# Alternating the two heads of a unit in the product of attention weights and values

### What does this kernel compute?

```python
# x: (512, 128) per core, Wq, Wk, Wv, Wo: (128, 128)
q, k, v = (split_heads(x @ W.T) for W in (Wq, Wk, Wv))   # 16 heads, width 8
s = einsum('hqd,hkd->hqk', q, k) / sqrt(8)
s = where(causal, s, -inf)
a = softmax(s, axis=-1)
x = x + merge_heads(einsum('hqk,hkd->hqd', a, v)) @ Wo.T
```

### What was edited?

The loop over the key blocks becomes the outer one, the loop over the two heads the inner one. For four key blocks the order was A0 A1 A2 A3 B0 B1 B2 B3 and is now A0 B0 A1 B1 A2 B2 A3 B3. Operands, outputs, number of products and the semaphore behind the last one are as they were.

```diff
-                    for h in range(2):
-
-                        head = 2 * pair + h
-                        rows = slice(VALUE_ROWS * (head % 4), VALUE_ROWS * (head % 4) + VALUE_ROWS)
-                        for k in range(j + 1):
+                    for k in range(j + 1):
+                        for h in range(2):
+
+                            head = 2 * pair + h
+                            rows = slice(VALUE_ROWS * (head % 4), VALUE_ROWS * (head % 4) + VALUE_ROWS)
                             ins = eng.matmul(P[rows, 6 + j % 2, T * (head // 4):T * (head // 4) + T], c_v[:, k, head, :], c_pT[:, n % 2, h, T * k:T * k + T], start=k == 0, stop=k == j)
                     ins.then_inc(signals["mixed"], 1)
```

### What did one profiled run look like?

One profiled execution on the slowest core, in us unless ns is written; L12 is line 12 of the kernel. 1 busy time (PEld: TensorE's weight loads), 2 busy tenths in 40 slices (PEclk: granted clock), 3 DMA queues, 4 the chain that ended last, 5 costly groups with the idle time before them and its releaser, 6 DMA issues.

```text
span 875.1 us, 19196 instructions; the slowest of 8 cores (867.6 to 875.1 us)
## 1 busy us (share of the span) xinstructions
PE 542.8 (62%) x7840; PEld 410.3 (47%) x7852; DVE 583.7 (67%) x1411; ACT 388.8 (44%) x939; POOL 181.8 (21%) x201
## 2 busy tenths in 40 slices
PE   4899667775776568767758995531366555452511
PEld 2799435643562246635734674330365454441410
DVE  4996589959863697589665664687488133127786
ACT  2222256544550265356435663784053321121982
POOL 4462362023201431062110000000142202220000
PEclk9999667988796678989986998655577555555655
DMA  7430000000000000000000000000000000000000
GB/s 173 134 107 1 1 0 1 2 0 1 1 1 0 0 1 2 1 1 1 1 0 1 1 2 1 0 0 0 1 1 4 5 4 4 4 4 1 0 1 12
DMA packets 12606, 10.49 MB, mean 12 GB/s; under 512 B 6519, under 2 KB 11238, under 8 KB 12390
## 3 DMA queue, kind: packets, MB, share of 16 engines
q1 hardware_dynamic: 12518, 9.26, 4.0%
HBM read 9.00 MB, written 0.26 MB: 11 GB/s over the span
## 4 chain that ended last, share of the span: by engine, by line
PE 37%; DVE 32%; ACT 15%; issue 12%; POOL 1%; DMA 1%; SPq 0%; DVEq 0%; POOLq 0%; ACTq 0%
ACT arena L1472 7%; PE P L1739 6%; PE P L472 5%; PE P L1334 3%; ACT arena L742 3%; PE P L1719 3%; PE P L1320 3%; PE P L881 2%; DVE small L607 2%; DVE arena L602 2%; DVE arena L628 2%; DVE small L638 2%; DVE arena L601 1%; PE P L889 1%; DVE arena L613 1%
## 5 line engine op out<-in xcount | busy, mean ns | idle before, releaser
L1739 PE MATMUL P<-arena 32*32 32x17 f32 x3840 | 63.3, 207 | 47.1 <-issue 46.9
L1739 PEld LDWEIGHTS P<-arena 32*32 32x32 f32 x3840 | 58.7, 145 | 48.0 <-issue 47.9
L1428 DVE TENSOR_SCALAR_CACHE_REDUCE arena<-arena,route 1x512 f32<-1x512 f32 x90 | 66.0, 733 | 3.2
L1472 ACT ACTIVATE arena<-arena,phase_bias 1x512 f32<-1x512 f32 x98 | 60.9, 706 | 11.3 <-DVE arena L1423 11.2
L1682 ACT ACTIVATE arena<-P 128x136 f32<-128x136 f32 x60 | 17.3, 288 | 97.1 <-PE P L1739 97.1
L229 POOL TENSOR_TENSOR small<-small,minus_half 128x4 f32<-128x4 f32 x11 | 11.1, 1012 | 224.5 <-DVE small L940 216.2
L472 PE MATMUL P<-arena 128*128 128x128 f32 (+1 forms) x448 | 53.5, 277 | 5.0 <-issue 3.1
L472 PEld LDWEIGHTS P<-arena 128*128 128x128 f32 x448 | 51.7, 192 | 6.8 <-issue 4.7
L742 ACT ACTIVATE arena<-P,small 128x128 f32<-128x128 f32 x128 | 45.0, 382 | 5.4 <-DVE small L638 5.2
L1040 PE MATMUL P<-masks,arena 128*128 128x128 f32 x40 | 10.2, 403 | 56.4 <-DVE arena L979 29.6
L1250 ACT ACTIVATE arena<-P,small 128x128 f32<-128x128 f32 (+3 forms) x64 | 30.1, 524 | 19.8 <-DVE small L1177 19.8
(11 more groups left out here) (328 smaller groups left out, 1625.0 us busy)
## 6 DMA issues: line engine op xcount, KB each, us to landing
wqkv<-in_L_ffn_wqkv SPq DMA_DIRECT2D x1, 1536.0 KB
gwa<-in_gates_a SPq DMA_DIRECT2D x1, 1088.0 KB, 5.0
turnt<-in_rope SPq DMA_DIRECT2D x2, 512.0 KB, 8.1
masks<-in_masks SPq DMA_DIRECT2D x1, 896.0 KB, 7.7
w<-in_L_ffn_w SPq DMA_DIRECT2D x1, 682.0 KB
wwo<-in_L_ffn_wo SPq DMA_DIRECT2D x1, 512.0 KB
fw<-in_routed_w SPq DMA_DIRECT2D x1, 320.0 KB
x<-in_x SPq DMA_DIRECT2D x1, 256.0 KB, 3.2
```

Source lines behind the costliest of these rows:

```text
L1428: link(eng.tensor_scalar(clipped[:, t % 2, :], raised[:, done % PHASE, :], 1.0 if t == 0 else route[:, SUM:SUM + 1], 0.0, ALU.min, ALU.add ...
L1472: eng.activation(raised[:, done % PHASE, :], less_base[:, :], ACT.Exp, bias=phase_bias[0:1, t:t + 1]).then_inc(scaled, 1)
L1739: ins = eng.matmul(bank_[rows, b], g_turned[rows, g % TURNED_SLOTS, at, place - 1], g_prefix[rows, TILE_BLOCKS * j + b, place - 1], start= ...
```

### How fast was the old version?

| | us |
|---|---|
| time, median of 3 runs | 879.41 (875.79 to 880.02) |
| the profiled execution's own time | 876.87 |
| its span on the slowest core | 875.1 |
| spans of the 8 cores | 867.6 to 875.1 |
| TensorE busy | 542.8 |
| VectorE busy | 583.7 |
| ScalarE busy | 388.8 |

### What was predicted before the run?

The prediction took TensorE to bound the causal stage. Gains of 0.50, 0.30 and 0.12 us a unit, eight units each, summed to 7.4 us; 7 us taken off gave 872.5 us, range 865 to 878.

### Did it help?

The edit saved 0.52% of the run time.

The changed kernel takes 872.06 us (median of 7 runs, 870.86 to 874.63). The kernel before took 875.80 us (median of 7; the three runs in the table of before are among them). The medians are over all runs; the ratios here compare mean times and leave out the runs in a slower state, in which cores of one die show a lower granted clock. The ratio is 0.9948, 95% interval 0.9923 to 0.9973: faster by about 4.6 us (875.8 x 0.0052), with an interval of 2.4 to 6.7 us. The medians alone differ by 3.7 us. Faster is clear of the noise; faster by over 0.5% is not, as the interval goes from 0.27% to 0.77%. The profiled execution took 873.58 us, its span 871.8 us.

The account below looks back on a forecast made before the run.

Parts of the forecast that it names:

- What bounds the stage: In the causal stage, TensorE bounds; products of weights and values are the largest part, 1.46 us for 16 passes.
- ScalarE did leave room: In the causal stage, a unit of four key blocks costs ScalarE 1.97 us, so nearly all the gain reaches the end.
- The main cause: In the value products, alternating heads lets two column groups work at once, one loading beside the other's streaming.
- the quick spacing between the heads: In the old order, passes come 54 ns apart where output changes partitions, against 127 ns inside the first head.
- The size, 7 us: Over the causal stage, eight units of each size give 7.4 us, of which 7 us was taken off the kernel.
- the term for units of two key blocks: In the value products of units with two key blocks, an estimated gain of 0.12 us a unit.
- the forecast's sum of 7.4: Over the causal stage, eight units of each size at 0.92 us together: 7.4 us.
- The rival for no change: In the value products, passes stay some 110 ns apart despite alternation: 878 us; chance of within 0.5%: 0.28.
- the quick middle: Between a unit's two heads, passes 54 ns apart; the no-change rival put this down to work queued behind the first head.
- 60 ns a pass: In the alternated value products, the estimated price of a pass: 0.96 us for 16, 0.72 us for 12.
- the terms for three and four key blocks: In the value products, estimated gains of 0.30 us a unit with three key blocks and 0.50 us with four.
- The forecast's way to 882 us: In the causal stage, denser work draws 20 us more half-speed clock, costing 10 us; chance of slower: 0.04.

### Why was the prediction right, and where it was not?

In short: the 4.6 us come from f32 streams of two heads that run side by side on TensorE, which took the products of a unit with four key blocks (16 passes) from 1.46 to 1.00 us and of one with three (12 passes) from 1.02 to 0.78. A unit is one query block and two heads; each product of 128 keys is two passes; a column group is the part of the array that goes with the 32 output partitions of one head.

**What bounds the stage: right.** The forecast said that TensorE sets the end in the causal attention and that a gain there reaches the end. The chain of waits stays on it unit after unit, before and after. On cores with the same time at the low clock the stage became 5.3 us shorter, as much as the products themselves (5.3 us summed over all units), and the kernel 4.6 us faster (ratio 0.9948, 0.9923 to 0.9973). ScalarE did leave room: its 1.97 us for a unit of four key blocks are less than the 2.56 us from one such unit to the next after the change.

**The main cause: right in that two column groups overlap, wrong in what overlaps.** The forecast read the quick spacing between the heads as one group loading beside the other's streaming. Halving the streamed columns in the old order, with the loads unchanged, took a further pass from 110 to 57 ns, and with alternation from 55 to 28 ns. So the f32 stream of 128 columns is what takes the 110 ns, and two groups stream at the same time. With the same alternation but both heads in one group, 16 passes took 1.86 us instead of 1.00 and the kernel became slower (887.1 us against 877.5): the second group is the cause, not the order by itself.

The Trainium skill, page "TensorEngine Tiling (Array Packing)", section "Tiling Modes", says that tiles operate independently, so that different ones can load and multiply in parallel. The trace agrees: a further pass costs 110 ns in one group and 55 ns in two that take turns.

**The size, 7 us: too large, most by the term for units of two key blocks.** The forecast took 0.50, 0.30 and 0.12 us off a unit of four, three and two key blocks, eight of each. The chains show 0.46, 0.24 and 0.01. The last missed by far (by its own price, 8 x 60 ns against the 0.57 us of the chain, it should have been 0.09 and not 0.12, but that is the small part): the forecast took the overlap in the old order for one boundary between two passes and gave every unit something for more boundaries. In fact one change of head overlapped about four passes. Against the kernel with both heads in one group, where nothing overlaps (0.99, 1.43 and 1.86 us), the old order had saved 0.42, 0.41 and 0.40 us for 8, 12 and 16 passes, and four passes are 4 x 108 = 430 ns. With four passes to a head, that is all there is to overlap. With alternation in the units of one and two key blocks alone, 8 passes took 0.56 us against 0.57 before (the kernel's time, ratio 0.9988 with an interval of 0.9964 to 1.0012, is too coarse to show it), and alternating only after every second key block, four passes at a time, gave nearly the whole gain (ratio 0.9936; 1.02 us for 16 passes).

The last two units are the other thing left out. Their 32 passes follow each other over four column groups, so they had three changes of group in the old order already, and became 0.53 us shorter (2.41 to 1.88) and not twice 0.46. Of the 2.1 us between the forecast's sum of 7.4 and the 5.3 found, 0.9 lie in the units of two key blocks, 0.5 in those of three, 0.3 in those of four and 0.4 in these last two.

The trace of the kernel before hints at this where one looks finely. Stretches of 20 ns, line 1334 alone, of the unit that begins at 519.02 us (in each, TensorE's and the weight loads' busy time with the number of records, then the clock):

```profile
519.48:519.50 0.02, 0.02 (x3) 0.02 (x1) 1.00 0.00 0
519.50:519.52 0.02, 0.02 (x4) 0.02 (x3) 1.00 0.00 0
```

At 519.50 the loads in progress go from one to three. I read this as the start of the second head, 0.48 us after the first, which is four or five passes at 110 ns; the records do not name the head, but with both heads in one group no such stretch of a unit of 16 passes had more than two loads in progress. The first head has eight passes, so about four of its own are still to come. The forecast had seen the middle of this overlap (seven records in a slice of 90 ns) but not how long it was.

**The rival for no change: half right.** It said that the quick middle comes only from work queued up behind the first head, and that passes would stay 110 ns apart. The overlap in the old order was indeed some four passes long and no more. But it is not bound to the end of a long first head: with the heads in turn it went on through the unit, and a further pass cost 55 ns and not 110.

**60 ns a pass: slightly wrong in form.** After the change a further pass costs (1.00 - 0.78) / 4 = 55 ns, beside some 0.12 us fixed for a unit. So 12 and 16 passes took 0.78 and 1.00 us and not 0.72 and 0.96, which is what the terms for three and four key blocks were too large by.

**The clock: the feared loss did not come.** The forecast's way to 882 us was a stretch of low clock 20 us longer. It lasted 16.4 us of the stage before and 17.9 us after in the mean of the cores, and varies more than that from core to core (13.6 to 20.5 us before). From cores with more and with less of it, 1 us at the low clock made the stage 0.4 us longer (77.8 against 75.0 us with 20.5 and 13.7 us of it, before), so the 1.5 us cost about 0.6 us; whether the change causes them is open.

**The predicted time, 872.5 us, lies nearer to the measured 872.06 than the reasoning earned.** It was 7 us below 879.4, the median of three runs of the kernel before, and over seven runs that kernel took 875.8. The gain was 4.6 us and not 7; the miss in the baseline and the miss in the gain cancelled, which is luck.

### What carries over to other kernels?

Where small f32 products go to different 32-partition groups of the output, give TensorE work for a second group before the first has more than about four passes (two f32 products) in a row. A finer mix brought next to nothing more here (1.00 instead of 1.02 us for 16 passes), and an alternation within one group brought nothing at all. Before pricing such a change, read two things from the old trace: what a further pass costs (two unit sizes, divided by the difference), and how much of the overlap is already there (the time at which the second group's loads begin). What is left is half of all passes less that overlap: here 8 x 108 ns less 0.40 us, 0.46 us, for 16 passes. Count an overlap between one unit and the next as well where nothing stands between them. Then ask which engine comes next: here VectorE and ScalarE entered the chain once streams of half the length had brought 16 passes down to 0.57 us.

### What did the runs show of the hardware?

- A pass of an f32 product with 128 contracted rows, 32 output partitions and 128 streamed columns takes 108 to 110 ns at a granted clock of 1.00 when passes go to one column group, and 57 ns with 64 columns. Two groups in turn take 55 and 28 ns a pass. Whether it is the part of the array or the way into the output partitions that only one pass of a group can use at a time was not told apart; both go with the 32 partitions.
- A single change of column group overlapped 0.40 to 0.42 us, about four passes, whether a head had 4, 6 or 8 of them; in 32 passes over four groups, eight at a time, the three changes overlapped 1.21 us, 0.40 us each. That TensorE holds about four passes of a busy group and goes on to the next is how I read it; whether it is a queue of each group or a common reach ahead is open.
- A weight load is recorded with 110 ns in all of these kernels, also where passes are 28 ns apart. Its recorded length is no measure here of what it costs.
